# PSUM banks given out by age in place of in turn, in an attention and feed-forward kernel

**Profile.** The page is one execution under the profiler, slowest core; times in us unless marked ns, Lnnn a source line. Parts: engine busy times, 40 slices in busy tenths (PEclk is TensorE's granted clock), DMA queues, the critical chain, the costliest instruction groups (busy, mean ns, idle before and its releaser), DMA issues.

```text
span 263.1 us, 6471 instructions; the slowest of 8 cores (259.6 to 263.1 us)
## 1 busy us (share of the span) xinstructions
PE 236.4 (90%) x2352; PEld 120.3 (46%) x2352; DVE 210.2 (80%) x323; ACT 188.3 (72%) x369; POOL 128.8 (49%) x278
## 2 busy tenths in 40 slices
PE   0898688999998999997999999899899999997996
PEld 0644422334435635743463554344343554542686
DVE  3499799979998997998469999999999788762163
ACT  1624267798887788877856767887988888989631
POOL 4102635884335479666563597182626114426242
PEclk9999955999999999999999999999999999999999
DMA  5525746337302000125530303546003000000001
GB/s 123 140 74 144 227 131 178 107 94 212 81 4 83 1 4 2 33 83 153 161 105 1 82 2 92 156 106 169 10 1 86 4 1 24 5 1 4 1 13 50
DMA packets 32231, 19.40 MB, mean 74 GB/s; under 512 B 1732, under 2 KB 31560, under 8 KB 32200
## 3 DMA queue, kind: packets, MB, share of 16 engines
q1 hardware_dynamic: 32008, 18.92, 26.5%
q10 hardware_dynamic: 192, 0.07, 0.1%
HBM read 11.05 MB, written 7.67 MB: 71 GB/s over the span
## 4 chain that ended last, share of the span: by engine, by line
PE 63%; DVE 14%; issue 6%; ACT 5%; POOL 5%; DMA 5%; SPq 1%; ACTq 0%; POOLq 0%; DVEq 0%
PE o_bank L707 19%; PE act_bank L688 12%; PE vec_bank L675 11%; DVE neg_max L951 8%; PE vec_bank L832 5%; PE act_bank L823 4%; ACT probs L848 4%; PE act_bank L646 2%; PE vec_bank L774 2%; DMA qk_stack<-qk_dram 2%; DMA qk_dram<-parts 2%; DMA x_all<-in_x 1%; PE vec_bank L805 1%; PE act_bank L774 1%; PE act_bank L818 1%
## 5 line engine op out<-in xcount | busy, mean ns | idle before, releaser
L848 ACT ACTIVATE probs<-act_bank 128x512 f32<-128x512 f32 x256 | 139.1, 596 | 29.8 <-PE act_bank L688 20.9
L951 DVE TENSOR_REDUCE neg_max<-vec_bank 128x2 f32<-128x1024 f32 x128 | 150.9, 1215 | 8.8 <-PE vec_bank L675 8.2
L707 PE MATMUL o_bank<-probs,v_sb 128*32 128x256 f32 x1024 | 75.8, 390 | 0.0
L688 PE MATMUL act_bank<-qk_stack 64*128 64x256 bf16 x512 | 52.0, 279 | 6.6 <-ACT probs L848 5.3
L675 PE MATMUL vec_bank<-qk_stack 64*128 64x512 bf16 x256 | 51.7, 403 | 5.0 <-DVE neg_max L951 2.8
L688 PEld LDWEIGHTS act_bank<-qk_stack 64*128 64x128 bf16 x512 | 19.8, 95 | 35.1 <-ACT probs L848 24.4
L707 PEld LDWEIGHTS o_bank<-probs,v_sb 128*32 128x32 f32 x1024 | 23.9, 109 | 25.9 <-issue 13.3
L1153 POOL CAST max_parts<-neg_max 128x8 bf16<-128x8 f32 x32 | 6.1, 191 | 60.1 <-DVE neg_max L951 59.8
L675 PEld LDWEIGHTS vec_bank<-qk_stack 64*128 64x128 bf16 x256 | 12.5, 94 | 38.2 <-issue 20.1
L1000 DVE SCALAR_TENSOR_TENSOR act_sb<-fc_t,act_bank 128x512 f32<-128x512 f32 x16 | 11.0, 686 | 10.3 <-ACT fc_t L921 10.2
L823 PEld LDWEIGHTS act_bank<-hT,ints 128*128 128x128 f32 x128 | 16.8, 192 | 1.3 <-ACT hT L915 0.8
(11 more groups left out here) (100 smaller groups left out, 276.8 us busy)
## 6 DMA issues: line engine op xcount, KB each, us to landing
qk_stack<-qk_dram SPq DMA_DIRECT2D x10, 512.0 KB, 5.2
qk_dram<-parts SPq DMA_DIRECT2D x20, 192.0 KB, 2.4
qk_stack<-qk_dram SPq DMA_DIRECT2D x4, 384.0 KB, 3.7
qk_dram<-parts SPq DMA_DIRECT2D x12, 128.0 KB, 2.2
qk_dram<-parts SPq DMA_DIRECT2D x3, 288.0 KB, 4.3
rows_sb<-in_row_t SPq DMA_DIRECT2D x1, 704.0 KB
trig<-in_trig_t SPq DMA_DIRECT2D x2, 256.0 KB, 5.0
qk_stack<-qk_dram SPq DMA_DIRECT2D x2, 256.0 KB, 4.8
```

What stands on the lines that cost most here:

```text
L688: mm = nc.tensor.matmul(banks[s][:, a * HT:(a + 1) * HT], k_stack[item % 2][rows, 2 * g + a, kc * P:(kc + 1) * P], q_stack[item % 2][rows, ...
L707: mm = nc.tensor.matmul(o_bank[32 * j:32 * j + 32, HT * pair:HT * pair + HT], v_sb[item % 2][:, kc, col:col + VCOLS], probs[:, e % PBUF, s ...
L848: nc.scalar.activation(probs[:, u % PBUF, s].rearrange("p a n -> p (a n)"), act_bank[n % ACT_RING][:, :], ACT.Exp, scale=SCALE).then_inc(a ...
L951: nc.vector.tensor_reduce(neg_max[:, n % 2, qt, :, a], vec_bank[:, first:first + 2, :], AX_X, ALU.max, negate=True).then_inc(vec_read, 1)
```

**Starting point.**

| | before |
|---|---|
| time, median of 3 runs | 265.52 us (264.68 to 266.24) |
| profiled execution, its own time | 264.89 us |
| span of its slowest core (core 5) | 263.1 us |
| spans of the 8 cores | 259.6 to 263.1 us |
| TensorE matmuls busy | 236.4 us (90%) |
| VectorE busy | 210.2 us (80%) |
| ScalarE busy | 188.3 us (72%) |
| GpSimd busy | 128.8 us (49%) |

**Reference program.**

```python
# x: 16 x 512 x 128, 16 heads of 8, feed-forward width 512 (weights dequantized from integers)
def attn(x, qkv_w, qkv_b, out_w, out_b):
    q, k, v = split(x @ qkv_w + qkv_b)               # to 16 heads of 8
    q, k = apply_rotary(q), apply_rotary(k)
    weights = softmax(einsum('bhqd,bhkd->bhqk', q, k) * 8 ** -0.5)
    return merge(einsum('bhqk,bhkd->bhqd', weights, v)) @ out_w + out_b

def ffn(x):                                          # its own norm, with gamma and beta
    h = layernorm(x) * gamma + beta
    return x + 0.5 * (silu(h @ w1 + b1) @ w2 + b2)

x = x + attn(layernorm(x), *weights_a);  x = ffn(layernorm(x))
x = x + attn(layernorm(x), *weights_b);  x = ffn(layernorm(x))
```

**Patch.** Both kinds of banks go to the use whose bank was given out longest ago. For `vec_bank` the age of a place is that of the younger of its banks, and places that start at an even bank come first when ages tie (they tie only while banks are unused). For `act_bank` a bank that `fc1` took counts as given out 1.5 uses later (`FC1_HOLD`). TensorE waits for the use that last held the bank, whichever it was, and every reader looks the bank up in `ACT_BANK`. The numbers of nearly all jobs are replaced, so the jobs of an engine stand in another order; no job is added or dropped. In the diff below only some of these numbers are shown, and one of the readers of `act_bank`.

```diff
--- before.py
+++ after.py
@@ -67,94 +67,95 @@
 ON_POOL = {'xn': (4, 5, 6), 'hn': (0, 4)}
 ROWS_ON_SYNC = (4, 5, 6, 7, 8, 9, 10, 11, 12, 13, 14, 15, 16, 17, 18, 19, 24, 25, 26, 27, 28, 29, 30, 31)
+FC1_HOLD, SMALL_HOLD = 1.5, 0
 WARM_UP = (0, 24)
...
 PLACES = {
...
-    ('v',): (-10.19, 3.74, 3.75, 6.83, 80.40, 80.94, 99.08, 110.31),
+    ('v',): (-15.59, -6.59, 3.95, 6.63, 80.23, 80.55, 80.83, 100.20),
-    ('pick', 1): (-10.76, -10.75),
+    ('pick', 1): (-12.53, -1.70),
-    ('pick', 0): (-16.07, -13.90),
+    ('pick', 0): (-23.34, 0.07),
-    ('o_copy',): (27.14, 41.35, 59.04, 78.18, 101.84, 119.55, 134.13, 162.97),
+    ('o_copy',): (26.55, 41.44, 59.22, 79.05, 101.84, 119.26, 133.34, 167.60),
-    ('fc1', 0): (40.92, 54.25, 70.84, 86.95, 113.16, 134.95, 174.79, 267.71),
+    ('fc1', 0): (40.61, 53.93, 69.76, 85.86, 112.71, 134.27, 183.14, 297.89),
-    ('fc1', 1): (41.00, 55.61, 72.63, 87.06, 120.92, 170.20, 234.41, 291.86),
+    ('fc1', 1): (40.65, 55.74, 73.64, 86.87, 120.52, 174.39, 209.00, 307.97),
-    ('fc2', 0): (43.83, 56.48, 73.02, 88.69, 127.90, 188.35, 223.90, 350.25),
+    ('fc2', 0): (43.66, 56.79, 73.71, 88.35, 127.60, 228.62, 244.34, 449.12),
-    ('fc2', 1): (44.79, 56.59, 73.07, 88.84, 129.17, 238.71, 317.99, 364.48),
+    ('fc2', 1): (44.94, 57.16, 74.05, 88.50, 128.99, 247.02, 423.56, 451.90),
...
@@ -197,28 +198,37 @@
 
 VEC = places(vec_uses)
 ACTQ = places(act_uses)
-ACT_USES = list(ACTQ)
 ACT_READ = places(lambda job: act_uses(job) if job[0] != "fc1" else [])
 
 
 def vec_banks():
 
-    first, free_at, last = {}, 0, [None] * VEC_BANKS
-    before = {}
+    first, before, last = {}, {}, [-1] * VEC_BANKS
     for use in VEC:
         width = 2 if use[0] == "max" and JOINED else 1
-        if free_at + width > VEC_BANKS:
-            free_at = 0
-        banks = range(free_at, free_at + width)
-        held = [last[b] for b in banks if last[b] is not None]
-        first[use], before[use] = free_at, max(held) if held else None
-        for b in banks:
+        places = [*range(0, VEC_BANKS - width + 1, 2), *range(1, VEC_BANKS - width + 1, 2)]
+        at = min(places, key=lambda b: max(last[b:b + width]))
+        held = max(last[at:at + width])
+        first[use], before[use] = at, held if held >= 0 else None
+        for b in range(at, at + width):
             last[b] = VEC[use]
-        free_at = (free_at + width) % VEC_BANKS
     return first, before
 
 
+def act_banks():
+
+    bank, before, held = {}, {}, [None] * ACT_RING
+    free_at = list(range(-ACT_RING, 0))
+    for use, n in ACTQ.items():
+        b = min(range(ACT_RING), key=lambda b: free_at[b])
+        bank[use], before[use] = b, held[b]
+        held[b] = use
+        free_at[b] = n + (FC1_HOLD if use[0] == "fc1" else SMALL_HOLD if use[0] in ("max_t", "x_t", "attn_t") else 0)
+    return bank, before
+
+
 VEC_BANK, VEC_BEFORE = vec_banks()
+ACT_BANK, ACT_BEFORE = act_banks()
 
 
 def finished(kind, u):
@@ -632,14 +642,12 @@
                 return vec_bank[:, VEC_BANK[use], :]
 
             def act_slot(use):
-                n = ACTQ[use]
-                if n >= ACT_RING:
-                    last = ACT_USES[n - ACT_RING]
-                    if last[0] == "fc1":
-                        pe.wait_ge(silu_done[last[2]], last[1] + 1)
-                    else:
-                        pe.wait_ge(act_read, ACT_READ[last] + 1)
-                return act_bank[n % ACT_RING]
+                last = ACT_BEFORE[use]
+                if last is not None and last[0] == "fc1":
+                    pe.wait_ge(silu_done[last[2]], last[1] + 1)
+                elif last is not None:
+                    pe.wait_ge(act_read, ACT_READ[last] + 1)
+                return act_bank[ACT_BANK[use]]
 
@@ -846,11 +854,11 @@
                         n = ACTQ["exp", u, s]
                         act.wait_ge(act_filled, n + 1)
                         nc.scalar.activation(probs[:, u % PBUF, s].rearrange("p a n -> p (a n)"),
-                                             act_bank[n % ACT_RING][:, :], ACT.Exp, scale=SCALE).then_inc(act_read, 1)
+                                             act_bank[ACT_BANK["exp", u, s]][:, :], ACT.Exp, scale=SCALE).then_inc(act_read, 1)
...
```

More of the change, by code:

```diff
@@ L74 @@
     ('warm_up',): (-64.15, -29.82),
[L75 to L89, removed]
@@ L90 @@
-    ('prepare',): (-106.24,),
-    ('pick', 1): (-10.76, -10.75),
-    ('pick', 0): (-16.07, -13.90),
-    ('max',): (0.30, 1.30, 2.30, 3.30, 4.30, 5.30, 6.32, 7.30, 8.31, 9.30, 10.30, 11.32, 12.32, 13.30, 14.31, 15.30,
[9 rows of a table removed]
[L103 to L110, removed]
[8 rows of a table removed]
-    ('constants',): (-112.74, -70.54),
[9 rows of a table removed]
-    ('part_out', 0): (None, None, -17.36, 23.10, 56.57, 62.32, 87.27, 101.55),
@@ L130 @@
[L130 to L134, removed]
-    ('o_copy',): (27.14, 41.35, 59.04, 78.18, 101.84, 119.55, 134.13, 162.97),
-    ('o_t',): (27.75, 42.90, 59.57, 79.71, 103.09, 125.29, 136.25, 171.67),
@@ L137 @@
[L137 to L144, removed]
@@ L145 @@
-    ('h_t',): (39.02, 51.94, 64.66, 84.34, 110.64, 133.28, 166.47, 243.95),
-    ('fc1', 0): (40.92, 54.25, 70.84, 86.95, 113.16, 134.95, 174.79, 267.71),
-    ('silu', 0): (40.66, 53.75, 67.50, 86.96, 112.38, 135.03, 180.22, 269.46),
-    ('fc1', 1): (41.00, 55.61, 72.63, 87.06, 120.92, 170.20, 234.41, 291.86),
-    ('silu', 1): (40.75, 55.95, 69.58, 88.08, 120.42, 177.39, 226.53, 300.44),
-    ('fc2', 0): (43.83, 56.48, 73.02, 88.69, 127.90, 188.35, 223.90, 350.25),
-    ('fc2', 1): (44.79, 56.59, 73.07, 88.84, 129.17, 238.71, 317.99, 364.48),
@@ L152 @@
-    ('layer_weights',): (-44.59,),
+    ('ln_stat',): (-379.49, -374.48, -62.19, -60.83, 45.59, 57.32, 74.42, 89.08),
+    ('ln_in',): (-347.52, -345.94, -11.97, -11.96, 47.14, 57.65, 75.94, 90.92),
+    ('x_t',): (-126.62, -94.34, 0.71, 2.07, 51.22, 60.11, 80.36, 93.44),
+    ('pick_tables',): (-228.48,),
+    ('qk',): (-51.62, -51.61, 1.40, 4.07, 51.95, 60.48, 82.62, 95.84),
+    ('swap',): (-286.09, -88.16, 3.54, 13.43, 52.94, 60.82, 86.28, 97.05),
+    ('rope',): (-161.80, -130.62, -50.81, -16.47, 49.88, 60.00, 84.61, 94.49),
@@ new lines @@
+    ('rope_sum',): (-131.72, -117.86, -44.09, 17.38, 51.02, 61.39, 87.16, 95.94),
+    ('split_hi',): (-75.71, -63.89, 7.69, 20.38, 55.97, 62.74, 88.83, 98.51),
+    ('split_rest',): (-94.02, -86.93, -25.94, 10.76, 55.07, 61.22, 88.12, 101.32),
+    ('first_parts',): (-518.99,),
+    ('split_mid',): (-82.29, -82.28, 16.00, 25.02, 56.62, 62.52, 90.91, 101.19),
+    ('split_lo',): (-74.01, -63.00, 1.65, 18.86, 55.29, 61.86, 91.38, 103.49),
+    ('other_parts',): (-351.16,),
+    ('stack',): (-284.27, -283.66, -226.31),
@@ new lines @@
+    ('prepare',): (-342.47,),
+    ('pick', 1): (-12.53, -1.70),
+    ('pick', 0): (-23.34, 0.07),
+    ('max',): (0.30, 1.30, 2.31, 3.30, 4.30, 5.30, 6.32, 7.30, 8.31, 9.30, 10.30, 11.32, 12.32, 13.30, 14.32, 15.30,
[9 rows of a table added]
+    ('split_max',): (-55.73, -38.53, -17.34, -8.69, 5.41, 12.64, 21.58, 31.73, 38.14, 42.04, 43.99, 47.87, 49.58,
+        53.11, 58.39, 62.59, 78.33, 81.05, 82.30, 89.74, 93.12, 101.73, 104.58, 112.72, 114.16, 114.17, 115.89, 120.21,
+        126.54, 130.32, 131.53, 156.10),
+    ('clear',): (-90.83, -69.74),
@@ new lines @@
+    ('max_t',): (5.13, 11.23, 15.00, 18.35, 22.08, 27.10, 28.72, 33.30, 38.09, 40.70, 46.06, 51.18, 54.95, 58.47,
+        62.20, 73.67, 79.59, 86.77, 87.51, 92.79, 98.21, 102.28, 103.52, 111.96, 114.40, 116.92, 122.22, 125.30,
+        126.90, 133.16, 135.68, 143.47),
+    ('exp',): (9.03, 9.66, 11.49, 12.37, 13.83, 15.55, 15.92, 17.65, 17.80, 20.12, 21.08, 21.36, 22.50, 22.86, 23.67,
[8 rows of a table added]
+    ('constants',): (-198.50, -185.12),
[9 rows of a table added]
+    ('part_out', 0): (None, None, -163.46, 3.68, 56.74, 66.58, 88.09, 99.76),
@@ new lines @@
+    ('weights',): (-4.52, 3.14, 6.70, 6.71, 10.19),
+    ('part_out', 1): (None, None, -136.25, 25.97, 56.80, 72.44, 89.17, 106.95),
+    ('part_out', 2): (None, None, -18.72, 27.51, 58.10, 72.85, 91.90, 108.71),
+    ('x_biased',): (27.06, 40.79, 51.87, 79.95, 87.25, 97.56, 113.26, 175.63),
+    ('low_stack',): (None, 23.53, 62.11, 96.78),
+    ('o_copy',): (26.55, 41.44, 59.22, 79.05, 101.84, 119.26, 133.34, 167.60),
+    ('o_t',): (28.21, 42.69, 60.07, 79.85, 102.34, 125.62, 140.88, 179.85),
@@ new lines @@
+    ('high_stack', 0): (None, 31.61, 73.18, 110.33),
+    ('attn_t',): (28.76, 44.24, 60.34, 80.52, 104.03, 127.56, 144.90, 186.56),
+    ('high_stack', 1): (None, 32.61, 77.90, 111.64),
+    ('out',): (31.75, 45.28, 60.91, 80.78, 105.61, 127.84, 154.17, 192.71),
+    ('high_stack', 2): (None, 39.93, 86.21, 114.41),
+    ('post_stat',): (32.06, 48.31, 61.14, 80.99, 105.67, 128.52, 157.31, 202.46),
+    ('ln_post',): (37.76, 50.20, 61.50, 82.36, 109.55, 131.20, 168.43, 218.43),
+    ('x2_base',): (38.97, 49.31, 63.67, 81.96, 128.50, 151.34, 173.32, 527.10),
@@ new lines @@
```

(32 more changed lines are left out.)

**Estimate beforehand.** The prediction took TensorE to bound the kernel from 40 us on. From 265.5 us it took 2.0 us of bank waits, counting 0 for start and tail, giving 263.5 us, with a range of 261.0 to 266.4 us.

**After the run.** New time over old: 0.994, so faster.

| | before | after |
|---|---|---|
| time, median of 12 runs each | 264.9 us (263.86 to 266.24) | 263.49 us (262.35 to 264.55) |
| ratio, with its 95% interval | | 0.994 [0.9921, 0.9959] |
| profiled execution, its own time | 264.89 us | 263.74 us |
| span of its slowest core (core 5 in both) | 263.1 us | 261.9 us |
| median span of cores 0 to 3, and of 4 to 7 | 262.3 and 261.3 us | 259.1 and 260.0 us |

The kernel became 0.6% faster.

What follows compares the result with a forecast made beforehand.

Steps and rivals of the forecast that it cites:

- TensorE bounds the kernel: From 40 us on, TensorE's matmuls, busy for 236.36 us, set the time; all engines' work stays, so only idle time can go.
- The choice of banks: From 40 to 240 us, TensorE's matmuls wait 5.0 us for bank readers; age rule and new order save some 2 us.
- The wait of 1.2 us for the normalized rows: TensorE's 1.2 us wait behind the normalized rows, said to have nothing to do with banks.
- VectorE's wait for scores: VectorE waits 8.2 us in 17 places for TensorE's scores; little counts, as TensorE is mostly at other work meanwhile.
- The start and the tail: First 20 us and last 12 us hang on transfers and single-job chains; may shift some tenths either way, counted as 0.
- the strongest way to the slower side: New order adds transfer waits or lower-clock time, 3.0 us against 0.5 saved: 268.0 us; slower by over 0.5% had chance 0.18.

**Why the predicted time was right and its reasons were only partly so.**

The forecast was 263.5 us, from 265.5 us less 2.0 us, and the change was measured at 263.49 us against 264.9 us, ratio 0.994 [0.9921, 0.9959]. That the time agrees to 0.01 us is luck: the gain was 1.4 us and not 2.0 us, the kernel before came out 0.6 us lower over twelve runs than over the three that the forecast started from, and the waits that were to shrink grew. In its points:

- **TensorE bounds the kernel and only its idle time can be saved: right.** Its matmuls were busy for 236.4 us before and 236.8 us after, and the idle rest fell from 26.7 to 25.1 us in the profiled executions.
- **The choice of banks takes some 2 us from the 5.0 us that TensorE waits for ScalarE and VectorE to read a bank: this step failed.** Those waits rose to 6.0 us (4.3 to 5.7 us for ScalarE's exponentials, 0.7 to 0.3 us for the reductions). The wait for the exponentials goes with the order and not with the rule: on the same core it was 4.3 us in the old order with banks in turn and 4.6 us with banks by age, and 5.7 to 6.1 us in the new order whatever the rule. What the rule saved were waits for VectorE's SiLU product, which read ScalarE's banks second and of which the forecast had none. With the old order of jobs and banks by age the kernel took 265.17 us, ratio 0.9996 [0.998, 1.0013].
- **The wait of 1.2 us for the normalized rows was set aside as no matter of banks: true, but the new order took it away.** With the new order and banks in turn it was gone, with some 1.7 us of smaller waits for GpSimd and VectorE, and the kernel took 264.46 us, ratio 0.9985 [0.9966, 1.0004], which is not clear of no gain. That order brought two new waits, 0.92 us of a max for the reduction just before it and 0.70 us of an exp for a bank that VectorE's SiLU product still read.
- **VectorE's wait for scores counts for little: right.** It grew from 8.2 to 12.3 us while the time fell.
- **The start and the tail count for 0: near enough.** On the slowest core TensorE was busy for 0.3 us more in the first 40 us, and idle for 4.1 in place of 3.9 us behind 240 us. There the clock from 40 to 60 us was 0.74 in place of 0.83, which is 20 x 0.09 / 0.5 = 3.6 us more at the lower of its two levels, as the strongest way to the slower side had it (a longer stretch at the lower clock). That core gained 1.2 us in the profile, while the median core of each die gained 1.3 and 3.2 us.

**The main cause.** The gain is that of the new order of jobs together with ScalarE's banks given out by age, and neither part has it alone. In spans averaged over the cores and runs: 261.7 us before, 261.9 us with the rule alone, 261.2 us with the order alone, 259.9 us with both. In the new order, ScalarE's banks by age alone took 263.66 us, ratio 0.9931 [0.9894, 0.9969] and mean span 259.9 us, which is all of it; the score banks by age alone took 264.54 us and 261.0 us. So of 1.8 us some 0.5 us are the order's and 1.3 us come with ScalarE's banks. Each use of these takes one bank, so by age alone they would go out in turn: all of the 1.3 us comes from counting the bank of fc1 (the first feed-forward product) as given out 1.5 uses later, which keeps the next job off a bank that VectorE's SiLU product still reads. The traces show where. With ScalarE's banks in turn TensorE falls behind by 0.27 us near 82 us and 0.06 us near 105 us, by 0.24 us at small transposes near 152 us, and by 0.7 us at the exp right behind them, together 1.3 us. The score banks' own wait (0.92 us) hardly counts, since 0.6 us of it are given back at the first scores of the third item, where the whole change waits 0.6 us longer.

**What the first reading of the traces had wrong.** The most visible difference, the pair of normalizing instructions that took 2.54 us beside GpSimd's rope products and 0.60 us after the change, was not worth its 1.2 us. With three jobs of the kernel before moved so that the two no longer met, the wait was gone and the kernel took 265.69 us, ratio 1.0017 [0.9992, 1.0042], with a mean span 0.3 us shorter (261.4 us); by the traces 0.5 of the 1.2 us were kept. The projection's copies now stood ahead of the exponentials, and TensorE waited 0.38 and 0.82 us for those. With the transpose of the normalized rows alone moved later the kernel took 265.84 us, ratio 1.004 [1.0018, 1.0063]: TensorE waited 1.68 us for ScalarE, which waited for VectorE.

What stays open: which moves of the new order, of the many around 120 us, keep the 0.5 us that it brings with banks in turn. That the meeting of the normalizing pair with the rope products is some of it is likely and not shown.

**What to carry to other kernels.**

Where every engine runs a fixed list of jobs, try a rule for buffers together with the order it was made for: here each alone was worth 0 to 0.5 us of a mean span, and both 1.8 us. A buffer that two engines read one after the other (tanh, then the product) should count as given out later than it was, so that the next job in need of a buffer takes another; where each job takes one buffer, a rule by age without this does nothing. And a wait in a trace is worth its length only if no other wait stands hidden behind it; move the one job, and see whether the time moves.

**What the runs showed of the hardware.**

- VectorE's normalizing instruction (128x128, float32, SBUF to SBUF) took 0.34 us alone and 1.30 to 1.32 us when GpSimd's product of 1.27 us ran at the same time: one that began 0.04 us after the product ended 0.1 us after it, and the next met the next product in the same way. GpSimd's instruction was not slowed: 1.28 us there, 1.28 us in the kernel after, where the two don't meet. The Trainium skill, "SBUF — State Buffer", section "Who interferes with whom", says that an instruction of this kind may take the port pair shared with GpSimd, that whoever starts first has it for the whole instruction and that the other blocks; the trace agrees, with GpSimd first by 0.04 us.
- GpSimd was held up where VectorE came first. In the kernel after, one of GpSimd's `rstd_post` products took 1.20 us on core 5; it began 0.06 us after VectorE's rope sum of 0.68 us, which reads two SBUF tensors. On all 8 cores this one took 1.20 to 1.22 us and the other 15 took 0.70 to 0.72 us.
- A rise of the waits named in a list can go with a shorter time: those of TensorE for ScalarE's banks went from 4.3 to 5.7 us while the kernel gained 1.4 us.
